# Ternary weights of a feed-forward layer: the threshold compare moves to VectorE, and the engines' orders are searched anew

**Profile.** How to read it: one execution, slowest core, us unless ns; L and a number is a source line. 1 busy time by engine, 2 the same in 40 slices (tenths; PEclk the granted TensorE clock), 3 DMA queues, 4 the chain that set the end, 5 groups by cost and what they waited for, 6 DMA issues and landing times.

```text
span 98.2 us, 1855 instructions; the slowest of 8 cores (97.5 to 98.2 us)
## 1 busy us (share of the span) xinstructions
PE 83.2 (85%) x636; PEld 50.2 (51%) x637; DVE 74.9 (76%) x179; ACT 57.6 (59%) x93; POOL 45.6 (46%) x112
## 2 busy tenths in 40 slices
PE   1999757999999998999999999979989678496850
PEld 0344445554565434796447787557738434033620
DVE  3799999999485656946755968587868789999780
ACT  6048979898859949647045422686488415617220
POOL 6888226611300695097889208850069761500000
PEclk9999999999999999999999999999999999999999
DMA  1658998999994000000000000000000000000002
GB/s 63 115 135 151 320 239 182 248 281 306 267 278 151 12 3 0 0 0 0 0 0 7 0 0 0 0 0 0 7 0 0 7 0 0 3 0 0 0 24 83
DMA packets 7945, 7.08 MB, mean 72 GB/s; under 512 B 960, under 2 KB 7872, under 8 KB 7936
## 3 DMA queue, kind: packets, MB, share of 16 engines
q1 hardware_dynamic: 7936, 6.96, 26.7%
HBM read 6.70 MB, written 0.26 MB: 71 GB/s over the span
## 4 chain that ended last, share of the span: by engine, by line
PE 37%; DVE 17%; SPq 16%; DMA 12%; ACT 10%; issue 5%; DVEq 0%
DMA f<-in_f1T 12%; PE pair L548 8%; PE pair L518 8%; SPq L384 7%; PE pair L570 3%; PE pair L574 3%; DVE qscale L1234 3%; SPq L383 3%; ACT f1q L669 2%; PE pair L605 2%; PE pair L537 2%; ACT query_stackA L678 2%; PE pair L623 2%; DVE PA L1227 2%; PE pair L407 2%
## 5 line engine op out<-in xcount | busy, mean ns | idle before, releaser
L301 PE MATMUL pair<-onesb 128*128 128x512 bf16 x33 | 10.7, 449 | 5.0 <-POOL identb L816 2.1
L715 ACT ACTIVATE PA<-pair 128x1024 f32<-128x1024 f32 x12 | 12.1, 1024 | 2.3 <-PE pair L574 1.3
L1129 DVE TENSOR_REDUCE neg_maxA<-pair 128x8 f32<-128x1024 f32 x8 | 9.7, 1221 | 0.3 <-PE pair L469 0.2
L738 ACT ACTIVATE tB<-pair,route_half 128x128 f32<-128x128 f32 x16 | 4.6, 375 | 7.1 <-PE pair L518 7.1
L548 PE MATMUL pair<-w2T,PA 128*128 128x256 f32 x36 | 8.7, 386 | 0.0
L301 PEld LDWEIGHTS pair<-onesb 128*128 128x128 bf16 x33 | 3.1, 110 | 9.2 <-issue 4.3
L941 POOL TENSOR_TENSOR f<-f,f_scales 128x512 f32<-128x512 f32 x4 | 5.9, 1481 | 4.0 <-DVE f_scales L1104 4.0
L678 ACT ACTIVATE query_stackA<-pair 32x1024 bf16<-32x1024 bf16 (+1 forms) x5 | 5.0, 1014 | 4.5 <-PE pair L442 3.5
L518 PE MATMUL pair<-w1T,xTB 128*128 128x512 f32 x16 | 7.5, 592 | 0.0
L518 PE MATMUL pair<-w3T,xTB 128*128 128x512 f32 x16 | 7.5, 592 | 0.0
L548 PEld LDWEIGHTS pair<-w2T,PA 128*128 128x128 f32 x36 | 6.6, 190 | 1.5 <-issue 0.5
(11 more groups left out here) (204 smaller groups left out, 211.8 us busy)
## 6 DMA issues: line engine op xcount, KB each, us to landing
w1T<-in_w1T SPq DMA_DIRECT2D x1, 1024.0 KB, 8.0
w3T<-in_w3T SPq DMA_DIRECT2D x1, 1024.0 KB, 14.6
w2T<-in_w2T SPq DMA_DIRECT2D x1, 1024.0 KB, 13.4
f<-in_f1T SPq DMA_DIRECT2D x1, 1024.0 KB, 11.5
f<-in_f2T SPq DMA_DIRECT2D x1, 1024.0 KB, 10.4
x<-in_x SPq DMA_DIRECT2D x2, 128.0 KB, 2.8
WqT<-in_WqT SPq DMA_DIRECT2D x1, 256.0 KB, 9.0
WoutT<-in_WoutT SPq DMA_DIRECT2D x1, 256.0 KB, 8.4
```

Source lines behind the costliest of these rows:

```text
L301: nc.tensor.matmul(self.banks(part)[:, 0:BANK], onesb[:], onesb[:].unsqueeze(1).broadcast_to([P, BANK // P, P]), start=True, stop=True)
L715: op(dst[:, 8 * j:8 * (j + 1), :], ps[:].rearrange("p (h t) -> p h t", t=P), ACT.Exp, scale=scale).then_inc(S[name][s.tile], 1)
L738: ins = op(tB[u][:, (e0 + i) * HID:(e0 + i + 1) * HID], ps[:, i * HID:(i + 1) * HID], ACT.Tanh, scale=rt["half"][u][:, e0 + i:e0 + i + 1])
L1129: v.tensor_reduce(nm, ps[:].rearrange("p (h t) -> p h t", t=P), FREE, ALU.max, negate=True).then_inc(S["maxA"][u], 1)
```

**Old kernel.**

| | before |
|---|---|
| time, median of 3 runs | 100.39 us (100.08 to 101.26) |
| profiled execution | 100.02 us, span of its slowest core 98.2 us |
| TensorE matmul busy | 83.2 us (85% of the span), 636 instructions |
| VectorE busy | 74.9 us (76%) |
| ScalarE busy | 57.6 us (59%) |
| GpSimd busy | 45.6 us (46%) |
| granted TensorE clock, mean of each core | 0.991 to 1.000 |

**Computes.**

```python
x = x + xattn0(layernorm(x), ctx, ctx)          # stage A: 32 query heads
x = x + moe(layernorm(x), ...)                  # stage B: 8 experts, top 2, and a shared one
x = x + xattn1(layernorm(x), ctx, Wq, Wkv, Wout) # stage C: 16 heads
x = x + bit_ffn(layernorm(x), w1, w2)           # stage D

def weight_quant(w):                            # w1 (1024, 256), w2 (256, 1024)
    scale = clip(mean(abs(w), axis=-1, keepdims=True), 1e-05, None)
    quant = clip(round(w / scale), -1, 1) * scale
    return quant / scale, scale.T               # so -1, 0 or 1: 0 where 2 abs(w) <= scale
```

**Patch.** GpSimd's subtractions SQ1 and SQ2 are removed. VectorE's ternary part becomes two operations for each piece: a comparison of 2|w| with the scale, written as bf16 over the piece itself, and a product of two bf16 operands in place of the sign. The other three lists, the banks and the fillers are new as well: 33 fillers become 19, and none is left behind stage A. The lists of TensorE and ScalarE are left out here.

```diff
     "gpsimd": """
-        Z2/0 A0/0 Z3/0 Z1/0 Z0/0 A0/1 A2.0/0 A2.1/0 A2.2/0 KV/0 K3/0 A2.3/0 A2.0/1 A2.1/1 A2.2/1 A2.3/1 B0/0 R/0 SA1/0
-        B0/1 SQ1.0/0 SQ1.1/0 K3/1 C0/0 R/1 SA2/0 SQ2.0/0 C0/1 C4.0/0 SQ2.1/0 SQ1.2/0 C4.1/0 C4.0/1 C4.1/1 SQ2.2/0
-        SQ1.3/0 SQ2.3/0 D0/0 D0/1
+        Z0/0 A0/0 Z3/0 KV/0 A0/1 A2.0/0 A2.1/0 A2.2/0 A2.3/0 K3/0 A2.0/1 A2.1/1 A2.2/1 A2.3/1 K3/1 B0/0 Z2/0 R/0 SA1/0
+        B0/1 R/1 C0/0 SA2/0 Z1/0 C0/1 C4.0/0 C4.1/0 C4.0/1 C4.1/1 D0/0 D0/1
         """,
     "vector": """
-        A0/0 Z/0 A0n/0 KS/0 A1l/0 A0/1 A1.0/0 K2/0 A2.0/0 A0n/1 A2.1/0 K2/1 A1l/1 A2.2/0 A2.3/0 A2.0/1 A2.1/1 A3.3/0
-        A3.0/1 A2.2/1 A3.1/1 A2.3/1 A6.0/0 A3.2/1 A3.3/1 A6.1/0 B0/0 B0n/0 A5.1/1 B1/0 A6.0/1 A6.1/1 B2/0 B2s/0 B0/1
-        B3/0 B5.0/0 B0n/1 B4/0 S1.0/0 S1.1/0 SF1.0/0 B6/0 C0/0 B2/1 C0n/0 B2s/1 B3/1 C1/0 B5.0/1 B4/1 C2/0 C3.0/0 S2/0
-        SF1.1/0 B6/1 C0/1 C4.0/0 C0n/1 C1/1 C4.1/0 C2/1 K3.1/1 C3.0/1 C3.1/1 SF2.0/0 C4.0/1 C4.1/1 C8/0 SF1.2/0 C9/0
-        SF2.1/0 C10/0 D0/0 SF2.2/0 SF1.3/0 C8/1 D0m/0 D0n/0 SF2.3/0 C10/1 D0/1 D0m/1 D2.0/0 D2.1/0 D0n/1 D2c.0/0 D2c.1/0
-        D2.0/1 D2d.0/0 D2.1/1 D2d.1/0 D2c.0/1 D2c.1/1 D2d.0/1 D2d.1/1 D3.0/1 D4/0 D4/1
+        A0/0 Z/0 A0n/0 KS/0 A0/1 A1l/0 A0n/1 A1.0/0 A1l/1 A2.0/0 A2.1/0 K2/0 A2.2/0 K2/1 A2.3/0 A2.0/1 A2.1/1 A2.2/1
+        A3.0/1 A3.1/1 A2.3/1 A5.1/0 A6.0/0 A6.1/0 B0/0 B0n/0 A5.0/1 K3.0/0 A5.1/1 A6.0/1 B2/0 B2s/0 A6.1/1 B5.0/0 B0/1
+        B3/0 B0n/1 K3.1/0 B4/0 B1/1 S1.0/0 SF1.0/0 B2/1 B2s/1 B6/0 C0/0 S1.1/0 SF1.1/0 SF1.2/0 C0n/0 B3/1 C1/0 B5.0/1
+        B4/1 C2/0 C3.1/0 B6/1 C0/1 C4.0/0 C0n/1 S2/0 C4.1/0 SF2.0/0 C2/1 SF2.1/0 C3.0/1 SF2.2/0 C4.0/1 C4.1/1 C8/0 C9/0
+        SF1.3/0 C10/0 D0/0 SF2.3/0 C8/1 D0m/0 D0n/0 C10/1 D0/1 D0m/1 D2.0/0 D2.1/0 D0n/1 D2c.0/0 D2c.1/0 D2.0/1 D2d.0/0
+        D2.1/1 D2d.1/0 D2c.0/1 D2c.1/1 D2d.0/1 D2d.1/1 D4/0 D3.1/1 D4/1
         """,
 }
 
 
 FILL = """
-    K1/0:10 A3.0/0:3 C1/1:3 C3.0/1:2 C8/0:2 C9/1:3 D2.0/0:2 D1/1:3 D2.0/1:2 D3.0/0:3
+    K1/0:10 A1.0/0:2 A1.0/1:3 A3.0/0:1 A3.1/0:1 A3.2/0:2
     """
...
-            def SQ1(s, u, j):
-                s.wait("f1_scale", 2)
-                w = f1[:, j // 2, j % 2 * BANK:(j % 2 + 1) * BANK]
-                g.tensor_tensor(w, w, f1s[:, j % 2 * BANK:(j % 2 + 1) * BANK], ALU.subtract).then_inc(S["f1_over"][0], 1)
-
-            def SQ2(s, u, j):
-                s.wait("f2_scale")
-                w = f2[:, j // 2, j % 2 * BANK:(j % 2 + 1) * BANK].rearrange("p (k d) -> p k d", d=D)
-                g.tensor_tensor(w, w, f2s[:].unsqueeze(1).broadcast_to([P, BANK // D, D]), ALU.subtract).then_inc(S["f2_over"][0], 1)
-
             walk(pool, "gpsimd", {"Z0": Z0, "Z1": Z1, "Z3": Z3, "Z2": Z2, "KV": KV, "K3": K3, "A0": root("A"), "B0": root("B"), "C0": root("C"),
-                                  "D0": D0, "A2": A2, "C4": C4, "R": R, "SA1": SA1, "SA2": SA2, "SQ1": SQ1, "SQ2": SQ2})
+                                  "D0": D0, "A2": A2, "C4": C4, "R": R, "SA1": SA1, "SA2": SA2})
 
...
-            def ternary(s, f, over, dst, j):
+            def ternary(s, f, size, least, dst, j):
                 s.wait(f"{f}_sign", j // 2 + 1)
-                s.wait(f"{f}_over", j + 1)
-                v.scalar_tensor_tensor(out=dst, in0=over, scalar=0.0, in1=dst, op0=ALU.is_gt, op1=ALU.mult).then_inc(S[f"{f}q"][0], 1)
+                s.wait(f"{f}_abs", 2)
+                s.wait("f_sum", (1, 2)[f == "f2"])
+                above = size.bitcast(BF16)[:, 0:BANK]
+                k = least.shape[1] if len(least.shape) == 3 else 1
+                flat = least if k > 1 else least.unsqueeze(1)
+                chain(v.tensor_tensor(above.rearrange("p (k d) -> p k d", k=k), size.rearrange("p (k d) -> p k d", k=k), flat, ALU.is_gt))
+                v.tensor_tensor(dst, above, dst, ALU.mult).then_inc(S[f"{f}q"][0], 1)
 
             def SF1(s, u, j):
                 cols = slice(j % 2 * BANK, (j % 2 + 1) * BANK)
-                ternary(s, "f1", f1[:, j // 2, cols], f1q[:, j // 2, cols], j)
+                s.wait("f1_scale", j % 2 + 1)
+                ternary(s, "f1", f1[:, j // 2, cols], f1s[:, cols], f1q[:, j // 2, cols], j)
 
             def SF2(s, u, j):
-                ternary(s, "f2", f2[:, j // 2, j % 2 * BANK:(j % 2 + 1) * BANK], f2q[:, 2 * j:2 * j + 2, :].rearrange("p k d -> p (k d)"), j)
+                s.wait("f2_scale", 1)
+                ternary(s, "f2", f2[:, j // 2, j % 2 * BANK:(j % 2 + 1) * BANK],
+                        f2s[:].unsqueeze(1).broadcast_to([P, BANK // D, D]), f2q[:, 2 * j:2 * j + 2, :].rearrange("p k d -> p (k d)"), j)
 
 
             def A2(s, u, j):
```

More of the change, by code:

```diff
@@ L91 @@
     "tensor": """
[L92 to L100, removed]
+        K1/0@5 K2/0@6 A1.0/0@2 A1.1/0@5 K2/1@7 A2.0/0@0 A1.0/1@4 A2.1/0@2 A1.1/1@5 A2.2/0@0 A3.0/0@4 A3.1/0@6 A2.3/0@2
@@ new lines @@
+        A4.0/0@4 A3.2/0@1 A2.0/1@6 A4.1/0@4 A2.1/1@0 A3.3/0@2 A4.2/0@6 A2.2/1@4 A5.0/0@2 A4.3/0@0 A3.0/1@7 A3.1/1@6
+        A2.3/1@2 A4.0/1@4 A4.1/1@6 A5.1/0@0 A3.2/1@3 A6.0/0@1 A3.3/1@4 A6.1/0@5 A4.2/1@2 A4.3/1@0 K3.0/1@4 K3.0/0@6
+        A5.0/1@3 A5.1/1@7 B1/0@2 K3.1/0@1 A6.0/1@5 B2/0@0 A6.1/1@7 B3/0@2 B5.0/0@5 B4/0@6 B5.1/0@5 S1.0/0@4 S1.1/0@0
+        B1/1@2 B6.0/0@3 B5.2/0@6 B2/1@5 B6.1/0 B3/1@6 B4/1@4 B5.0/1@3 C1/0@0 B5.1/1@2 C2/0@7 B6.0/1@3 B5.2/1@5 C3.0/0@6
+        C3.1/0@2 B6.1/1 C4.0/0@4 S2/0@6 K3.1/1@2 C4.1/0@0 C1/1@5 C5.0/0@7 C2/1@5 C6.0/0@6 C5.1/0@4 C3.0/1@2 C3.1/1@0
@@ L101 @@
+        C6.1/0@4 C4.0/1@6 C4.1/1@2 C7.0/0@0 C7.1/0 C5.0/1@5 C8/0@1 C5.1/1@7 C6.0/1@2 C9/0@4 C6.1/1@0 C10/0@6 C7.0/1@2
+        C7.1/1 C8/1@6 C9/1@6 C10/1@3 D1/0@0 D2.0/0@1 D2.1/0@5 D1/1@1 D2.0/1@7 D2.1/1@3 D3.0/0@2 D3.1/0@7 D4/0@4 D3.0/1@0
+        D3.1/1@6 D4/1@7
         """,
     "scalar": """
-        A1h/0 K1/0 K2/0 K2/1 A1.1/0 A1h/1 A3.0/0 A4.0/0 A3.1/0 A1.0/1 A4.1/0 A1.1/1 A3.2/0 A5.0/0 A4.2/0 A4.3/0 A4.0/1
-        A5.1/0 A4.1/1 A4.2/1 A4.3/1 A5.0/1 S1.0/0 K3.0/0 B2/0 K3.1/0 S1.1/0 B3/0 B4/0 B5.1/0 S2.0/0 B1/1 B5.2/0 B2/1
@@ L105 @@
-        S2.1/0 B3/1 B4/1 B5.1/1 C2/0 B5.2/1 C3.1/0 K3.0/1 C5.0/0 C2/1 C5.1/0 C6.0/0 C6.1/0 C7/0 C5.0/1 C5.1/1 C6.0/1
-        C6.1/1 C7/1 C9/1 D1/0 D2.0/0 D2.1/0 D1/1 D2.0/1 D2.1/1 D3.0/0 D3.1/0 G/0 D3.1/1
+        A1h/0 K1/0 K2/0 A1h/1 A1.1/0 K2/1 A1.0/1 A1.1/1 A3.0/0 A3.1/0 A4.0/0 A3.2/0 A4.1/0 A3.3/0 A4.2/0 A5.0/0 A4.3/0
+        A4.0/1 A4.1/1 A3.2/1 A3.3/1 A4.2/1 A4.3/1 K3.0/1 B1/0 B2/0 S1.0/0 S1.1/0 B3/0 B4/0 B5.1/0 S2.0/0 B5.2/0 B2/1
+        S2.1/0 B3/1 B4/1 B5.1/1 C2/0 B5.2/1 C3.0/0 K3.1/1 C1/1 C5.0/0 C2/1 C5.1/0 C6.0/0 C3.1/1 C6.1/0 C7/0 C5.0/1
@@ L107 @@
+        C5.1/1 C6.0/1 C6.1/1 C7/1 C9/1 D1/0 D2.0/0 D2.1/0 D1/1 D2.0/1 D2.1/1 G/0 D3.0/0 D3.1/0 D3.0/1
         """,
     "gpsimd": """
-        Z2/0 A0/0 Z3/0 Z1/0 Z0/0 A0/1 A2.0/0 A2.1/0 A2.2/0 KV/0 K3/0 A2.3/0 A2.0/1 A2.1/1 A2.2/1 A2.3/1 B0/0 R/0 SA1/0
-        B0/1 SQ1.0/0 SQ1.1/0 K3/1 C0/0 R/1 SA2/0 SQ2.0/0 C0/1 C4.0/0 SQ2.1/0 SQ1.2/0 C4.1/0 C4.0/1 C4.1/1 SQ2.2/0
-        SQ1.3/0 SQ2.3/0 D0/0 D0/1
+        Z0/0 A0/0 Z3/0 KV/0 A0/1 A2.0/0 A2.1/0 A2.2/0 A2.3/0 K3/0 A2.0/1 A2.1/1 A2.2/1 A2.3/1 K3/1 B0/0 Z2/0 R/0 SA1/0
```

**Outcome.** Change in run time: +1.4%.

The changed kernel takes 101.51 us (median of 4 runs, 101.36 to 102.74) against 100.25 us before (4 runs): a ratio of 1.0136, 95% interval 1.0077 to 1.0196. It is slower by 1.4%, outside the forecast range. In the profiled execution the cores show a mean granted TensorE clock of 0.941 to 0.966 (0.912 to 0.966 over the four runs), where before it was 0.991 to 1.000.

What follows compares the result with a forecast made beforehand. TensorE was taken to set the pace in the middle, with work alternating between engines from 66 us and VectorE the engine that matters. 100.4 - 0.8 - 0.6 = 99.0 us, range 97.2 to 101.0 in 8 of 10 cases.

Steps and rivals of the forecast that it cites:

- The steps behind the residual keep their order, about 16 us: Behind the residual of stage C at 81.89 us: the steps were to keep their order and take about 16 us.
- The strongest way to the other side: Stage D without fillers: lower TensorE clock, 4 to 5 us of matmuls up to twice as long, 101.5 us; slower 0.16.
- 0.8 us from clearing VectorE ahead of stage D: Before 81.89 us: 2 to 3 us of ternary work leave VectorE's crowded stretch, mostly off the chain; 0.8 us credited.
- The rest goes where VectorE has gaps: Ternary pieces no longer behind the last C4, where two of five stay, were to run in gaps of VectorE.
- 0.6 us from the two fillers on the chain of stage C: Fillers ahead of D and C go; two of them stood on the chain with 0.60 us, credited as gain.
- The price of a piece: VectorE's ternary piece: compare 0.68 us plus bf16 product 0.34 to 0.68 us; eight take 8.2 to 10.9 us against 6.8.

**Why the prediction was wrong.**

The forecast was 99.0 us, faster; measured were 101.51 us, a ratio of 1.0136 (1.0077 to 1.0196). The main cause is that the change takes TensorE's fillers, multiplications of ones that only keep it busy, out of stage D. In the slowest core the granted clock falls from 1.00 to 0.50 between 85 and 95 us, and the stretch from the last residual addition of stage C to the end grows from 13.66 to 15.41 us. Two runs show it from both sides. With ten filler multiplications put back in stage D, and nothing else, that stretch was 13.66 us again in a core whose clock stayed up, and the ratio 0.991 (0.987 to 0.995). The kernel before, with its fillers behind stage A taken out, showed the same fall, 15.40 us in that stretch, and a ratio of 1.0121 (1.0073 to 1.0169).

- **"The steps behind the residual keep their order, about 16 us": this step failed, and it decides the sign.** TensorE's order is kept, the durations aren't: 13.66 us became 15.41 us. The two groups of eight transposes and the two of eight multiplications at the end take 2.14, 1.81, 1.71 and 1.39 us at the clock of 0.50, which rises during the last, and carry the chain; at full clock the last two take 1.06 and 1.03 us and most of the work ahead of them lies on VectorE.
- **The strongest way to the other side was the right mechanism with too small a chance.** It named the lower clock in stage D and gave 101.5 us, but "slower by over 1%" got 0.16. The profile before had a clock of 1.00 with a TensorE busy 5.64 of 8 us from 84 to 92 us, and 2.2 us of this was fillers that the diff deletes: the rows showed nothing about the clock without them. That its time was met is luck, as two errors of opposite sign meet in it. The forecast credits 1.4 us of gain ahead of the clock, where with the stage-D fillers put back the typical core at full clock gains 0.1 us (97.9 against 98.0 us). And it prices the clock at 2.5 us, from 4 to 5 us of matmuls on the tail; the chain before has 1.69 us of them, and the slowest core loses 1.75 us.
- **"0.8 us from clearing VectorE ahead of stage D": failed.** VectorE did get freer (7.93 against 8.63 us busy from 74 to 84 us), but the pieces there had stood in gaps of the chain: from the transposes that start the last attention output of stage C to the start of its residual it was 3.58 us before (78.31 to 81.89) and 3.64 us after (77.98 to 81.62). The relief was also put too high: the product stretched to 1.67 us ran at 43.1 us, so the five between 73 and 82 us took 3.8 us and not 4.8, and with 2.2 us for the two pieces left there, 1.6 us went and not 2 to 3.
- **"The rest goes where VectorE has gaps": failed.** Two pieces were put into stage B at 46.6 us, where they and a stretched normalization behind them held VectorE full until TensorE had to wait 0.91 us, in a stage where it is otherwise busy without a gap. Between the residuals of the two tiles there 14.94 us pass, 0.96 us more than before. With these two pieces moved to 55.8 us, where VectorE otherwise idles, and the fillers of stage D in, it was 14.24 us, and the ratio was 0.9836 (0.9753 to 0.992) against 0.991.
- **"0.6 us from the two fillers on the chain of stage C": held in part.** They are gone from the chain, but where they and the sixteen transposes behind them took 1.49 us, the transposes alone take 1.09 us. In the kernel before without its fillers behind stage A, the stretch from the residual of stage B to that of stage C was 0.28 us shorter (22.12 against 22.40 us). With the new orders as well it is 0.60 us shorter (21.80 us), which does not repay the 0.96 us of stage B.
- **The price of a piece held.** Compare and product take 0.68 and 0.42 us; all eight cost 9.8 us (5.5 + 2.6 + 1.7) where 8.2 to 10.9 us had been estimated. What the sum lacked is that at the old places this price falls on the chain: with the new operations in the old orders the stretch from the residual of stage B to that of stage C took 23.50 us, 1.10 us more than before, and the ratio was 1.0123 (1.0029 to 1.0218). Moving pieces away from there repaid that loss and brought little over the kernel before.

Two things stay open. Why the kernel before scatters more between its cores at full clock (a tenth of them at 99.4 us or more, where with the stage-D fillers put back the longest tenth began at 98.4) was not tried; the ratio of 0.991 comes from this scatter, since the typical core at full clock is only 0.1 us shorter. And in some cores the clock falls at 80 us already, ahead of stage D's fillers; five more fillers, ahead of two late parts of stage C, kept the mean clock above 0.99 in all 80 core records, but cost about 0.55 us there.

**What to carry to other kernels.**

A list of fillers that a diff shortens is a change of its own, to be priced before the one in the title: ask what TensorE does in front of its last dependent groups without them, and take the clock of 1.00 in the old trace as measured with them. A filler costs nothing where it runs while TensorE would wait anyway; three that shared their bank with the part just ahead had to wait for the same VectorE step as the work behind them, and held it up by about 0.55 us. Work taken off a busy engine pays only if it was on the chain, and where it lands it needs a gap in that engine's list, not just a lower average. When two traces are compared, compare stretches between the same two steps: the slowest cores of the two kernels here came to stage B 0.63 us apart, which hid a good part of a loss of 0.96 us there.

**What the runs showed of the hardware.**

- In the slowest core of the changed kernel the clock fell although TensorE never idled longer than 2.29 us in the 10 us before; in three other cores it fell between 80 and 81 us, with no idle time over 0.90 us from 76 us on. With some fillers in place it fell or held from core to core in the same program: of 80 core records with the stage-D fillers put back, 34 have a mean clock below 0.99 and are 0.7 us longer than the other 46 (98.6 against 97.9 us).
- A VectorE product of 0.42 us took 1.37 us, and a normalization of 0.41 us 1.35 us, while GpSimd summed two 128x512 pieces from 48.17 us on; elsewhere the same lines took 0.42 and 0.41 us, and the same product moved to 57.6 us, with GpSimd idle, took 0.42 us, while the normalization, left beside the sum, still took 1.27 us. (The Trainium skill, SBUF — State Buffer, "SBUF: two separate sides", says that GpSimd and some VectorE operations, those with two SBUF inputs among them, lock each other out for a whole instruction; the trace agrees as far as 1.37 against 0.42 us goes.) Removing GpSimd's eight subtractions thus did not end this contention; the sum that is left on GpSimd met a product that had been moved next to it.
